# A recurrent mixture-of-experts block on one core: routing in four parts instead of three, a reordered head, one chain for two inverse roots, and a tail in half batches

## The chip, the cores and the metric

The kernel runs on one core of a Trainium2 chip. The metric is the time of one execution on the device in microseconds (us), shorter is better. The core has TensorE (PE in the rows, its weight loads PEld), VectorE (DVE), ScalarE (ACT), GpSimd (POOL) and a queue that issues DMAs (SP).

## The reference

`x` has 16 batches of 512 tokens of 128 channels. Everything is float32.

```python
xn = _layernorm(x)                               # first norm
# s: a gated mixer over time
xm = norm(xn) * gamma + beta                     # a second norm, of xn
g, v = split(xm @ in_w + in_b)                   # 256 channels each
v = causal_dwconv(v, dw_w, 7 taps) + (scan(v, sigmoid(log_decay)) @ mix_w + mix_b)
s = xn + (sigmoid(g) * v) @ out_w + out_b
# f: a mixture of 8 experts, the best 2 for each token
top_vals, top_idx = top_k(xn @ Wr, 2); rw = softmax(top_vals)
f = sum over the 2 experts of rw * (silu(xn @ Wg[e]) * (xn @ Wu[e])) @ Wd[e] / sqrt(12)
return x + s * silu(f)
```

## The kernel before

The 16 batches of four blocks of 128 tokens fall into four stages of 3, 4, 5 and 4 batches (`STAGE_B`). For each token the two experts with the largest logits are chosen, and each token's record (its row of `xn`, the code of its experts, its weights) is scattered by POOL into `sorted_x`, a queue for each expert in HBM. The experts then work through 142 tiles of 128 sorted records; a stage's tiles can only be read when its batches are scattered, and stages begin at tiles 0, 16, 48 and 103 (`TILE0`). 

**The head** is all that comes before tile 0. DVE takes the statistics of x in four chunks of 12, 16, 20 and 16 blocks (`statistics`, `scales`; a chunk's inverse roots come from `inverse_root`, a chain of short instructions each waiting for the last). ACT normalises each batch (`normalise`), PE turns it (`turn`), ACT copies the turned batch out (`keep_turned`), PE multiplies it with the router's weights (`route_logits`). ACT also makes the high parts of the experts' weights (`expert_hi`) and DVE the low parts (`expert_lo`), since a float32 product is made of three products of rounded parts. The order on each engine is the order in which the code is written.

**A route** is the choice of experts and the places in the queues for one or more stages: `choose_first`, `choose_second` (on [128, blocks x 8] values), a count by two products on PE (`count`), `place_first`, `place_last`. ACT then makes the two weights (`weigh`). `ROUTES` says which stages a route covers. `number_tiles`, `find_tiles`, `sum_steps` and `keep_tiles` then find, for a stage, which expert each tile belongs to.

**The loop.** `experts_schedule` runs 18 iterations of eight tiles. In each iteration the mixer's work for one batch is woven in: `mixer_piece(b, n)` on each engine says what is done at slot n, of four slots after each of the eight tiles. The first iterations and the last are written out, those between are a hardware loop. `late_pieces(it, n)` puts the last route and the tile tables beside the tiles of the first iterations, on DVE, after the mixer's piece of the same slot. Of the mixer's pieces on DVE the rows name L1209 (a tap of the convolution), L1216 (the scan), L1239 (the low part of the state, `state_lo`; the second one of an iteration lets PE start `mix`, at piece 8), L1223 and L1234 (the sum with the mixed state and the gate), L1247 (s). L1290 is `x_lo`, L1352 the product of silu(gate) and up, one each per tile.

**POOL** scatters rows of stages 1 to 3 between the quads (four tiles) of the experts' results that it scatters back by `scatter_y`, and adds the output bias for a batch (`add_out_bias`) in every second quad. **The tail**: the last four batches (`FIN_IN` is 12) can only be finished when all tiles are scattered. SP reads both experts' rows of a batch (512 KB), DVE adds them, ACT applies silu, DVE multiplies by s, POOL adds x, SP stores the result.

Of the kernel before, what the change touches and what calls it, by code (L numbers as in the profile page):

```python
# [5 lines left out]
def recurrent_moe_block(nc, x, gamma, beta, in_w, in_b, dw_w, dw_b, log_decay, mix_w, mix_b,  # L6
# [4 lines left out]
    P = 128  # L11
# [22 lines left out]
    ROUTES = ((0,), (1, 2), (3,))  # L34
# [18 lines left out]
    LATE_COUNT = 16  # L53
# [28 lines left out]
    with ctx:  # L82
# [78 lines left out]
        mean, var, var_eps, rstd, nbias, newton, apart = (scratch(NS) for _ in range(7))  # L161
# [9 lines left out]
        late_logits = y01[:, stats_at:stats_at + RT[-1] * E]  # L171
        late_counts = y01[:, stats_at + RT[-1] * E:stats_at + 3 * RT[-1] * E]
        assert 3 * RT[-1] * E <= NS * 6
# [19 lines left out]
        logits = banks[UP]  # L193
# [80 lines left out]
        s_yb = [sem(f"y_rows_loaded_{n}") for n in range(SLOTS)]  # L274
        s_xb = [sem(f"x_back_loaded_{n}") for n in range(SLOTS)]
# [5 lines left out]
        def counts(r):  # L281
            gw = RT[r] * E
            if r == len(ROUTES) - 1:
                return banks[XT][:, P:P + gw], banks[XT][:, P + gw:P + 2 * gw]
            return banks[HT][:, 0:gw], banks[YP][:, 0:gw]
# [19 lines left out]
        def experts_schedule(fori, step):  # L305
# [5 lines left out]
            for it in range(5):  # L311
                iteration(it, True)
            with fori(5, FIN_QUAD // 2) as it:
                iteration(it, False)
# [13 lines left out]
        def hi_of(e):  # L328
            return gu_w[:, e * 4 * HID:e * 4 * HID + 2 * HID]

# [29 lines left out]

        def nth(b):
# [8 lines left out]
        def _(sp):  # L370
# [18 lines left out]
            load_x(0)  # L389
            load_x(1)  # L390
# [18 lines left out]
            for n in range(2, NORM_STEPS):  # L409
# [26 lines left out]
            def y_in(b):  # L436
                n = part_of(b)
                if n == 0:
                    sp.wait_ge(s_ysb, RING_FREE + -(-PT0[1] // QT))
                    if b >= SLOTS:  # L440
# [4 lines left out]
                             .rearrange("(p r) d -> p (r d)", p=P)).then_inc(s_yb[b % SLOTS], 16)  # L445

# [49 lines left out]
            for b in range(FIN_IN, B):  # L496
                y_in(b)
            for b in range(FIN_IN, B):
                result_out(b)
            for n in range(SLOTS):  # L500
                sp.wait_ge(s_out[n], 16 * (B // SLOTS))

        @block.gpsimd
        def _(pool):
# [121 lines left out]
            for q in range(QUADS):  # L626
                s = next((s for s in range(1, NSTAGES) if done < B0[s + 1] * S * TOPK), None)
                if s is not None:
                    left = B0[s + 1] * S * TOPK - done
                    due = (TILE0[s] - (5 if s < NSTAGES - 1 else 21)) // QT  # L630
                    burst = -(-left // max(due - q, 1))
                    for n in range(min(burst, left)):
                        scatter(done)
                        done += 1
# [11 lines left out]
            for b in range(FIN_IN, B):  # L646
                add_x(b)

        @block.scalar
        def _(act):  # L650
            def normalise(b):
                act.wait_ge(s_rn, 1 + next(c for c, (a, n) in enumerate(CHUNKS)
                                           if b * S < a + n))
                for t in range(b * S, b * S + S):
                    last = act.activation(records[:, t, 0:D], records[:, t, 0:D], ACT.Identity,  # L655
                                          scale=rstd[:, t:t + 1], bias=nbias[:, t:t + 1])
# [19 lines left out]
            def normalise_all(first, last):  # L676
                for b in range(first, last + 1):
                    if b < last:
                        normalise(b)
                    if b > first:  # L680
                        keep_turned(b - 1)

            normalise_all(0, 3)
            normalise_all(3, 5)
            act.wait_ge(s_params, 16 * 9)
            act.activation(decay_c, ld_c, ACT.Sigmoid).then_inc(s_dec, 1)
            weigh(0)
            normalise_all(5, 7)
            expert_hi(0)
            expert_hi(1)  # L690
            normalise_all(7, 9)
            expert_hi(2)
            normalise_all(9, 12)
            expert_hi(3)
            expert_hi(4)
            normalise_all(12, 14)
            weigh(1)
            expert_hi(5)
            normalise_all(14, 16)
            act.wait_ge(s_lg, B)  # L700
            act.activation(late_logits, logits[:, ROUTE_B[-2] * S * E:NS * E], ACT.Copy
                           ).then_inc(s_lgl, 1)

            def make_z(b, j):
                if j == 0 and past(b):
                    act.wait_ge(s_zt, b)
                elif j == 0:
                    act.wait_ge(s_xn, B)
                    act.wait_ge(s_n2, 14)
# [70 lines left out]
            expert_hi(E - 2)  # L780
            expert_hi(E - 1)
# [20 lines left out]
            def expert_step(i, k, ends, it):  # L802
                def beside(slot):
                    if mix_beside(it) is not None:
                        mixer_piece(mix_beside(it), 4 * k + slot)
                    if ends and it == 2 and 4 * k + slot == 1:
                        weigh(len(ROUTES) - 1)
# [789 lines left out]
```

## Time and profile before

| | |
|---|---|
| time, median of 3 runs | 670.86 us (670.62 to 671.73) |
| the profiled execution | 671.33 us, its span 669.6 us |
| PE busy | 590.1 us (88%) |
| DVE busy | 517.2 us (77%) |
| ACT busy | 400.7 us (60%) |
| POOL busy | 392.1 us (59%) |
| DMA | 58.34 MB, 87 GB/s over the span |
| chain that ended last | PE 69%, DVE 15%, issue 7%, ACT 4% |

The span runs from the first to the last instruction of the profiled execution; its time is 1.7 us longer than the span. Busy time is what an engine's instructions took. The shares are averages over a head, a loop and a tail with different limits, so they say little of what a change in one of them is worth. "issue" in the chain is time in which the profile shows no wait.

### The profile page before, as it was taken

The page shows a single profiled execution, that of the slowest core. Times are in us where ns is not written, and L with a number is a line of the kernel's source. Part 1 is how long each engine was busy: PE and PEld are TensorE (multiplying, and loading weights), DVE is VectorE, ACT ScalarE, POOL GpSimd, SP SyncE. Part 2 cuts the span into 40 slices and gives each one's busy share as a digit, 9 for nine tenths or more (in the row PEclk, how much of TensorE's full clock was granted, in tenths as well). Part 3 has the DMA queues.
Part 4 walks back from the last instruction along what each step waited for, and adds up shares of the span by engine and source line. Part 5 has one row for each costly group of instructions (what it writes and reads, how often), then busy time and mean ns, then how long its engine had stood idle before and what let it go on. Part 6 is the DMA issues. An engine that isn't in the chain of part 4 may idle for free.

```text
span 669.6 us, 14552 instructions
## 1 busy us (share of the span) xinstructions
PE 590.1 (88%) x3608; PEld 511.1 (76%) x3609; DVE 517.2 (77%) x1132; ACT 400.7 (60%) x893; POOL 392.1 (59%) x356
## 2 busy tenths in 40 slices
PE   2666699897989999999999999999999999999940
PEld 1566578686868788888888888888888878787940
DVE  6886767778797978788887869788787878988513
ACT  4485566465564657576666667575766667564631
POOL 4177556777674757786455657533343345758643
PEclk9999999898999999999999999999999999999985
DMA  8991222121211211221111112111111422546463
GB/s 200 330 249 49 63 57 59 57 73 58 58 57 41 59 49 47 82 65 48 52 48 44 51 49 57 48 40 32 40 32 38 163 65 82 174 138 190 134 195 112
DMA packets 68399, 58.34 MB, mean 87 GB/s; under 512 B 10272, under 2 KB 59552, under 8 KB 68352
## 3 DMA queue, kind: packets, MB, share of 16 engines
q1 hardware_dynamic: 59200, 38.64, 21.1%
q0 software_dynamic: 9152, 19.13, 8.8%
q8 instruction: 23, 0.38, 0.2%
q14 instruction: 24, 0.20, 0.1%
HBM read 33.48 MB, written 24.26 MB: 86 GB/s over the span
## 4 chain that ended last, share of the span: by engine, by line
PE 69%; DVE 15%; issue 7%; ACT 4%; DMA 1%; SPq 1%; POOL 1%; POOLq 0%; DVEq 0%; ACTq 0%
PE bank L1556 15%; PE bank L1378 12%; PE bank L1380 12%; PE bank L1379 12%; PE bank L1546 7%; PE bank L1485 4%; DVE acc_gates L1209 4%; PE bank L1395 2%; DVE work L1352 2%; PE bank L1387 2%; PE bank L1515 2%; DVE vpad L1216 2%; DVE chl L1239 1%; DMA xn<-in_L_attn_x_dram 1%; ACT xn L655 1%
## 5 line engine op out<-in xcount | busy, mean ns | idle before, releaser
L601 POOL DMA_INDIRECT y_tok<-work,to_row x142 | 167.5, 1180 | 160.7 <-ACT work L798 138.0
L562 POOL DMA_INDIRECT sorted_x<-xn,rows x128 | 135.6, 1059 | 58.8 <-issue 52.2
L1209 DVE SCALAR_TENSOR_TENSOR acc_gates<-vpad,params,acc_gates 128x512 f32<-128x512 f32 (+1 forms) x192 | 156.9, 817 | 2.6 <-issue 0.4
L1556 PE MATMUL bank<-dn_w,hid_t 128*128 x1136 | 151.0, 276 | 0.9 <-ACT work L798 0.7
L1556 PEld LDWEIGHTS bank<-dn_w,hid_t 128*128 128x128 f32 x1136 | 138.8, 193 | 1.4 <-issue 1.3
L1378 PE MATMUL bank<-gu_w,xhl 128*128 x284 | 127.3, 448 | 5.6 <-DVE work L1352 2.4
L829 ACT ACTIVATE hid_t<-bank 128x512 f32<-128x512 f32 x142 | 84.6, 596 | 74.0 <-PE bank L1546 73.4
L1352 DVE TENSOR_TENSOR work<-work,bank 128x512 f32<-128x512 f32 x142 | 97.2, 684 | 27.6 <-PE bank L1380 16.0
L1380 PE MATMUL bank<-gu_w,xhl 128*128 x284 | 113.3, 399 | 0.0
L1379 PE MATMUL bank<-gu_w,xhl 128*128 x284 | 112.6, 396 | 0.0
L1290 DVE TENSOR_TENSOR xhl<-bank,xhl 128x128 fp32r<-128x128 f32 x142 | 40.7, 287 | 72.9 <-ACT xhl L789 72.3
L822 ACT ACTIVATE work<-bank 128x512 f32<-128x512 f32 x142 | 84.8, 597 | 13.4 <-PE bank L1380 8.5
L789 ACT ACTIVATE xhl<-bank 128x128 fp32r<-128x128 f32 x142 | 38.9, 274 | 82.3 <-PE bank L1515 82.3
L1546 PE MATMUL bank<-ident,work 128*128 128x128 f32 x568 | 85.5, 273 | 0.0
L1546 PEld LDWEIGHTS bank<-ident,work 128*128 128x128 f32 x568 | 70.5, 141 | 17.4 <-issue 0.6
L1378 PEld LDWEIGHTS bank<-gu_w,xhl 128*128 128x128 f32 x284 | 54.1, 190 | 24.8 <-issue 16.2
L1380 PEld LDWEIGHTS bank<-gu_w,xhl 128*128 128x128 f32 x284 | 54.0, 190 | 12.3
L1379 PEld LDWEIGHTS bank<-gu_w,xhl 128*128 128x128 f32 x284 | 54.6, 192 | 5.9
L798 ACT ACTIVATE work<-bank,w_slot 128x128 f32<-128x128 f32 (+1 forms) x142 | 52.0, 367 | 4.5 <-PE bank L1556 2.8
L1515 PE MATMUL bank<-ident,work 128*128 128x128 f32 x142 | 39.4, 278 | 6.0 <-DVE xhl L1290 5.8
L1216 DVE TENSOR_TENSOR_SCAN vpad<-params,vpad 128x512 f32<-128x512 f32 x32 | 38.9, 1216 | 0.0
L750 ACT ACTIVATE chl<-vpad 128x512 fp32r<-128x512 f32 x32 | 20.1, 627 | 27.1 <-DVE vpad L1216 24.6
(166 smaller groups left out, 907.7 us busy)
## 6 DMA issues: line engine op xcount, KB each, us to landing
work<-sorted_x SPq DMA_DIRECT2D x142, 66.5 KB, 1.9
y<-y_tok SPq DMA_DIRECT2D x12, 512.0 KB, 4.9
xn<-in_L_attn_x_dram SPq DMA_DIRECT2D x8, 512.0 KB, 7.1
y<-in_L_attn_x_dram SPq DMA_DIRECT2D x16, 256.0 KB, 3.2
out_dram<-y SPq DMA_DIRECT2D x16, 256.0 KB, 2.2
y_tok<-work,to_row POOLq DMA_INDIRECT x142
gu_w<-in_L_ffn_Wg_dram SPq DMA_DIRECT2D x8, 256.0 KB, 6.9
gu_w<-in_L_ffn_Wu_dram SPq DMA_DIRECT2D x8, 256.0 KB, 6.5
```

The lines of the kernel that those rows point to most:

```text
L562: pool.indirect_dma_start(sorted_x[part_of(b)], bass.IndirectOffsetOnAxis(ap=rows[:, k, t:t + 1], axis=0), records[:, t, :], None).then_in ...
L601: pool.indirect_dma_start(y_tok[0 if t < PT0[1] else 1], bass.IndirectOffsetOnAxis(ap=to_row[:, t:t + 1], axis=0), y_ring[:, t % RING * D: ...
L822: act.activation(silu_h[:, k % 2, :], banks[GP][:, :], ACT.Silu).then_inc(s_fs, 1)
L829: act.activation(hid_t[:, (k - 1) % 2, :], banks[HT][:, :], ACT.Copy).then_inc(s_fht, 1)
L1209: V.scalar_tensor_tensor(out=a, in0=vpad[:, c, k:k + T], scalar=dww_c[:, c * K + k:c * K + k + 1], in1=a, op0=ALU.mult, op1=ALU.add).then_ ...
L1352: V.tensor_tensor(out=h, in0=h, in1=banks[UP][:, :], op=ALU.mult).then_inc(s_fh, 1)
L1378: mm(out_ps, stat[0], mov[0], start=start, stop=False)
L1379: mm(out_ps, stat[0], mov[1], start=False, stop=False)
L1380: return mm(out_ps, stat[1], mov[0], start=False, stop=stop)
L1515: nc.tensor.transpose(banks[XT][:, 0:P], x_slots[:, k, 0:D], ident[:, :]).then_inc(s_fx, 1)
L1546: last = nc.tensor.transpose(banks[HT][:, n * P:(n + 1) * P], silu_h[:, par, n * P:(n + 1) * P], ident[:, :])
L1556: last = mm(banks[YP][:, 0:D], hid_t[:, par, n * P:(n + 1) * P], dn_w[:, bass.ds(w + n * D, D)], start=(n == 0), stop=(n == HB - 1))
```

## The change

What it does, in six parts:

1. **Four routes.** `ROUTES` becomes `((0,), (1,), (2,), (3,))`. Routes 0 and 1 (12 and 16 blocks) are made in the head, routes 2 and 3 (20 and 16 blocks) beside the tiles: chosen in iterations 1 and 4, counted at tiles 16 and 40, placed in iterations 2 and 5. Before, route 1 covered stages 1 and 2 (36 blocks) in the head, and only the route of stage 3 was late. The tile tables of stages 1, 2 and 3 are made in iterations 0, 3 and 6, at slots 1, 5, 9 and 13 each; seven iterations are written out instead of five.
2. **The order in the head.** PE turns batch b+1 ahead of the logits of batch b across the ends of routes, ACT normalises batch b+1 ahead of copying batch b, all eight `expert_hi` come before the last batches, and the logits of each route get a PSUM bank of their own.
3. **Both inverse roots in one chain.** var + eps for the first norm and the value for the second are put side by side, and each chunk's chain runs on [128, 2 x blocks]. `second_scale` shrinks from 14 instructions to two.
4. **x ahead of the parameters.** SP issues four of the eight loads of x first instead of two.
5. **POOL's scatters by a table.** `rows_by(q)` spreads stage 2 over quads 5 to 9 (8 rows each; before 5 each over quads 2 to 9) and stage 3 over quads 12 to 19 (4 each; before 10 to 17).
6. **The tail in halves.** Each of the last four batches is read, added, put through silu, multiplied and stored in two halves, and DVE adds x in place of POOL.

```diff
-    ROUTES = ((0,), (1, 2), (3,))
+    ROUTES = ((0,), (1,), (2,), (3,))
-    LATE_COUNT = 16
+    LATE_R = 2
+    LATE_COUNT = (16, 40)
+    LATE_T0 = S * ROUTE_B[LATE_R]
+    LATE_ITERS = 7
...
+        ROW_QUADS = ((0, (TILE0[1] - 5) // QT), (5, (TILE0[2] - 5) // QT),
+                     (12, (TILE0[3] - 21) // QT))
...
-            load_x(0)
-            load_x(1)
+            for n in range(4):
+                load_x(n)
...
+            def turned(first, last):
+
+                for b in range(first, last):
+                    normalise(b + 1)
+                    keep_turned(b)
...
             def scales(c):
                 a, n = CHUNKS[c]
                 at_ = slice(a, a + n)
-                inverse_root(scaled, rstd[:, at_], var_eps[:, at_], newton[:, at_])
+                inverse_root(scaled, rstd[:, :, at_], var_eps[:, :, at_], newton[:, :, at_])
...
-            read_tiles(CHUNKS[2][0], CHUNKS[2][0] + 4)
+            read_tiles(CHUNKS[2][0], CHUNKS[2][0] + 12)
             choose_first(0)
             choose_second(0)
             place_first(0)
             place_last(0)
-            statistics(2, 4)
+            statistics(2, 12)
             scales(2)
+            choose_first(1)
+            choose_second(1)
+            place_first(1)
+            place_last(1)
             statistics(3)
             scales(3)
+            second_scale()
             number_tiles(0)
...
+                if it in (0, 3, 6):
+                    s = (0, 3, 6).index(it) + 1
+                    if n == 1:
                         number_tiles(s)
                     elif n == 5:
                         find_tiles(s)
+                    elif n == 9:
+                        sum_steps(s)
                     elif n == 13:
-                        sum_steps(s)
-                    elif n == 17:
                         keep_tiles(s)
+                elif it in (1, 4):
+                    r = (1, 4).index(it) + LATE_R
+                    if n == 5:
+                        choose_first(r)
+                    elif n == 13:
+                        choose_second(r)
+                elif it in (2, 5):
+                    r = (2, 5).index(it) + LATE_R
+                    if n == 1:
+                        copy_late_counts(r)
+                    elif n == 5:
+                        place_first(r)
+                    elif n == 13:
+                        place_last(r)
...
-            for b in range(FIN_IN, B):
-                sum_pairs(b)
-                if b > FIN_IN:
-                    times_s(b - 1)
-            times_s(B - 1)
+            halves = [(b, h) for b in range(FIN_IN, B) for h in range(2)]
+            sum_half(*halves[0])
+            for this, following in zip(halves, halves[1:]):
+                sum_half(*following)
+                result_half(*this)
+            result_half(*halves[-1])
...
+            turn(0)
+            logits_of(0, ROUTE_B[1] - 1)
+            route_logits(ROUTE_B[1] - 1)
+            turn(ROUTE_B[1])
+            logits_of(ROUTE_B[1], ROUTE_B[1] + 1)
+            count(0)
+            bias_product()
+            logits_of(ROUTE_B[1] + 1, ROUTE_B[2] + 1)
+            count(1)
+            logits_of(ROUTE_B[2] + 1, B)
```

How the change moves instructions, at three places. The first is ACT at the end of the head; L655 (after: L689) is `normalise`, L663 (L697) `keep_turned`, L673 (L707) `weigh`, L667 (L701) `expert_hi`, L701 (L748) the copy of the late logits, L711 (L758) z for the mixer. Before:

```order
L673 ACTIVATE xn<-y 128x36 x2
L667 ACTIVATE gu_w<-gu_w 128x1024
L655 ACTIVATE xn<-xn,y 128x128 x8
L663 ACTIVATE vpad<-bank 128x512 x2
L701 ACTIVATE y<-bank 128x128
L667 ACTIVATE gu_w<-gu_w 128x1024 x2
L711 ACTIVATE z<-xn,var_n 128x128 x4
```

And in the changed kernel:

```order
L701 ACTIVATE gu_w<-gu_w 128x1024
L689 ACTIVATE xn<-xn,y 128x128 x4
L697 ACTIVATE vpad<-bank 128x512
L701 ACTIVATE gu_w<-gu_w 128x1024
L689 ACTIVATE xn<-xn,y 128x128 x4
L697 ACTIVATE vpad<-bank 128x512 x2
L748 ACTIVATE y<-bank 128x288
L758 ACTIVATE z<-xn,var_n 128x128 x4
```

The last two parts of the experts' weights now stand ahead of the last batches, and only one copy, of 288 columns instead of 128, stands between the last logits and z.

The second is DVE in the head, at the start of route 1 (L933 before, L982 after; L924 is `expert_lo`, L907 and L959 end a chunk's `scales`). Before:

```order
L874 SCALAR_TENSOR_TENSOR var_n<-y,var_n 128x64
L924 TENSOR_TENSOR gu_w<-gu_w 128x1024 x2
L933 TENSOR_REDUCE y<-bank 128x36
L934 TENSOR_TENSOR y<-bank,y 128x288
L936 TENSOR_TENSOR y<-y,params 128x288
```

And in the changed kernel, with the end of the same route:

```order
L959 TENSOR_TENSOR y<-y 128x20
L982 TENSOR_REDUCE y<-bank 128x16
L983 TENSOR_TENSOR y<-bank,y 128x128
L985 TENSOR_TENSOR y<-y,params 128x128
...
L1083 TENSOR_REDUCE y<-y 128x16 x2
L1085 CAST rows<-y 128x2x16
L929 BN_STATS y<-xn 128x6 x16
L936 TENSOR_TENSOR y<-y 128x16
```

Route 1 moved from behind all statistics and the second norm to between chunks 2 and 3, and the statistics of chunk 3 now wait behind it.

The third is DVE in iteration 3, where the table of stage 2 is made (L1097, L1100 and L1105 to L1114 before; L1146, L1149 and L1154 to L1163 after), around the second L1239 (L1278). Before:

```order
L1097 TENSOR_TENSOR y<-y 128x935
L1100 TENSOR_REDUCE y<-y 128x55
L1239 TENSOR_TENSOR chl<-vpad,chl 128x512
L1290 TENSOR_TENSOR xhl<-bank,xhl 128x128
L1209 SCALAR_TENSOR_TENSOR acc_gates<-vpad,params,acc_gates 128x512
L1352 TENSOR_TENSOR work<-work,bank 128x512
L1105 TENSOR_TENSOR y<-y,tile_no 128x55
L1107 TENSOR_SCALAR tile_row<-y 128x55
L1109 TENSOR_SCALAR y<-y 128x55
L1112 TENSOR_SCALAR tile_expert<-y 128x55
L1114 TENSOR_SCALAR tile_code<-tile_expert 128x55
```

And in the changed kernel:

```order
L1154 TENSOR_TENSOR y<-y,tile_no 128x55
L1156 TENSOR_SCALAR tile_row<-y 128x55
L1158 TENSOR_SCALAR y<-y 128x55
L1161 TENSOR_SCALAR tile_expert<-y 128x55
L1163 TENSOR_SCALAR tile_code<-tile_expert 128x55
L1278 TENSOR_TENSOR chl<-vpad,chl 128x512
L1323 TENSOR_TENSOR xhl<-bank,xhl 128x128
```

`keep_tiles`, five instructions, moved from behind the second `state_lo` to ahead of it. Iterations 4 and 5 get the pieces that iterations 1 and 2 have, in the same slots.

## Rows read from the trace of the kernel before

**Rows 1.** Stretches: length, busy time (instructions) of each engine, PE clock, DMA share, GB/s

```profile
81.55:106.89 25.34, 23.27 (x125) 18.90 (x125) 15.74 (x47) 15.48 (x35) 14.75 (x15) 1.00 0.20 55
106.89:142.36 35.47, 33.14 (x199) 28.23 (x198) 26.84 (x59) 20.16 (x46) 26.52 (x26) 0.95 0.22 64
142.36:179.38 37.02, 33.42 (x200) 28.12 (x199) 28.84 (x60) 22.36 (x49) 27.45 (x25) 0.95 0.20 59
179.38:214.84 35.46, 32.41 (x199) 26.88 (x198) 30.15 (x66) 19.81 (x45) 22.24 (x19) 1.00 0.17 50
214.84:248.52 33.68, 32.36 (x199) 26.86 (x198) 28.34 (x66) 19.80 (x45) 21.32 (x19) 1.00 0.19 54
309.86:493.88 184.02, 183.72 (x1178) 160.33 (x1177) 149.76 (x276) 121.15 (x270) 96.47 (x82) 1.00 0.16 45
```

**Rows 2.** Timeline of DVE, head: start, duration, line, what, [idle before <-releaser]

```profile
14.67 2.63 DVE L881 BATCH_NORM_STATS2 y<-xn 128x6 f32<-128x128 f32 x12 [2.71 <-DMA xn<-in_L_attn_x_dram]
...
18.33 1.24 DVE L898 SCALAR_TENSOR_TENSOR y<-y 128x16 f32<-128x16 f32 x1
...
23.10 0.26 DVE L933 TENSOR_REDUCE y<-bank 128x12 f32<-128x96 f32 x1
...
30.42 3.18 DVE L881 BATCH_NORM_STATS2 y<-xn 128x6 f32<-128x128 f32 x16
...
37.47 3.18 DVE L881 BATCH_NORM_STATS2 y<-xn 128x6 f32<-128x128 f32 x16
...
58.47 0.46 DVE L933 TENSOR_REDUCE y<-bank 128x36 f32<-128x288 f32 x1 [3.92 <-PE bank L1395]
```

**Rows 3.** Timeline of PE, head

```profile
51.67 1.09 PE L1387 MATMUL bank<-ident,xn 128*128 128x128 f32 x4
...
54.12 1.09 PE L1387 MATMUL bank<-ident,xn 128*128 128x128 f32 x4
55.01 3.42 PE L1395 MATMUL bank<-route_w,vpad 128*128 128x8 f32 x16
```

**Rows 4.** Timeline of ACT, head

```profile
33.10 3.18 ACT L655 ACTIVATE xn<-xn,y 128x128 f32<-128x128 f32 x8
...
77.26 0.28 ACT L701 ACTIVATE y<-bank 128x128 f32<-128x128 f32 x1 [2.62 <-PE bank L1395]
```

**Rows 5.** Timeline of POOL, a mixer weight in the head, a scattered row in iteration 2

```profile
18.27 1.27 POOL L545 TENSOR_TENSOR mixw<-acc_gates,mixw 128x512 fp32r<-128x512 f32 x1
...
163.35 0.96 POOL L562 DMA_INDIRECT sorted_x<-xn,rows  x1 [0.31 <-issue]
```

**Rows 6.** Timeline of DVE, second half of a choice in iteration 1

```profile
124.75 0.28 DVE L933 TENSOR_REDUCE y<-y 128x16 f32<-128x128 f32 x1
...
126.97 0.68 DVE L1239 TENSOR_TENSOR chl<-vpad,chl 128x512 fp32r<-128x512 f32 x1
```

**Rows 7.** Timeline of DVE, iteration 3, and the first one without late pieces after 309.86

```profile
201.02 0.69 DVE L1239 TENSOR_TENSOR chl<-vpad,chl 128x512 fp32r<-128x512 f32 x1
...
203.09 0.21 DVE L1105 TENSOR_TENSOR y<-y,tile_no 128x55 int32<-128x55 f32 x1
...
326.39 0.68 DVE L1239 TENSOR_TENSOR chl<-vpad,chl 128x512 fp32r<-128x512 f32 x1
```

**Rows 8.** Timelines of ACT and DVE, iteration 2, after the late weights

```profile
150.63 1.28 ACT L822 ACT_TABLE_LOAD   x1
...
152.56 0.69 DVE L1352 TENSOR_TENSOR work<-work,bank 128x512 f32<-128x512 f32 x1 [1.22 <-ACT work L822]
```

**Rows 9.** Timelines of SP, DVE and POOL, tail

```profile
648.12 1.76 SPq L443 DMA_DIRECT2D dn_w<-y_tok  x4
...
651.77 0.69 DVE L1277 TENSOR_TENSOR dn_w<-dn_w 128x512 f32<-128x512 f32 x1 [10.87 <-DMA dn_w<-y_tok]
653.04 0.69 DVE L1277 TENSOR_TENSOR dn_w<-dn_w 128x512 f32<-128x512 f32 x1 [0.57 <-DMA dn_w<-y_tok]
...
659.04 2.86 POOL L617 TENSOR_TENSOR y<-y,dn_w 128x512 f32<-128x512 f32 x2 [0.63 <-DVE dn_w L1283]
```

More of the change, by code:

```diff
@@ L309, in iteration @@
                     step(it * 8 + k, k, ends, it)
-            for it in range(5):
+            for it in range(LATE_ITERS):
                 iteration(it, True)
-            with fori(5, FIN_QUAD // 2) as it:
+            with fori(LATE_ITERS, FIN_QUAD // 2) as it:
                 iteration(it, False)
@@ L329, in hi_of, with rows_by @@
             return gu_w[:, e * 4 * HID:e * 4 * HID + 2 * HID]
+        ROW_QUADS = ((0, (TILE0[1] - 5) // QT), (5, (TILE0[2] - 5) // QT),
+                     (12, (TILE0[3] - 21) // QT))
+        def rows_by(q):
+            n = B0[1] * S * TOPK
+            for s, (first, end) in enumerate(ROW_QUADS, 1):
+                share = min(max(q + 1 - first, 0), end - first)
+                n += -(-STAGE_B[s] * S * TOPK * share // (end - first))
+            return n
         def is_batch(b):
@@ L408, in _ @@
                          out_w.rearrange("(c p) n -> p c n", p=P)).then_inc(s_mixraw, 16)
-            for n in range(2, NORM_STEPS):
+            for n in range(4, NORM_STEPS):
                 load_x(n)
@@ L626, in _ @@
             for q in range(QUADS):
[L627 to L634, printed above, removed]
+                for n in range(done, rows_by(q)):
+                    scatter(n)
+                done = max(done, rows_by(q))
                 if q % 2 == 1 and q // 2 < B:
@@ L836, in _ @@
             for b in range(FIN_IN, B):
-                final_silu(b)
+                for h in range(2):
+                    act.wait_ge(s_f0[-1], half_nth(b, h))
+                    v = half(y_rows(b), h)[:, :, 0, :]
+                    act.activation(v, v, ACT.Silu).then_inc(s_fsi[-1], 1)
         @block.vector
@@ L1155, in _ @@
             keep_tiles(0)
[L1156 to L1163 removed]
+            for e in range(E):
                 expert_lo(e)
@@ L1392, in route_logits @@
                 pe.wait_ge(s_xte, b + 1)
+                r = min(LATE_R, next(r for r in range(len(ROUTES)) if b < ROUTE_B[r + 1]))
                 for j in range(S):
                     t = b * S + j
-                    last = mm(logits[:, t * E:(t + 1) * E], xn_t[b % 2][:, j * P:(j + 1) * P],
+                    last = mm(logits[r][:, t * E:(t + 1) * E],
+                              xn_t[b % 2][:, j * P:(j + 1) * P],
                               route_w[:, :], start=True, stop=True)
                 last.then_inc(s_lg, 1)
-            def turn_all(first, last):
-                for b in range(first, last + 1):
-                    if b < last:
-                        turn(b)
-                    if b > first:
-                        route_logits(b - 1)
             def count(r):
@@ L1425, in bias_product, with logits_of @@
                 last.then_inc(s_bmm, 1)
-            for r in range(len(ROUTES) - 1):
-                turn_all(ROUTE_B[r], ROUTE_B[r + 1])
-                count(r)
-                if r == 0:
-                    bias_product()
-            turn_all(ROUTE_B[-2], B)
+            def logits_of(first, last):
+                for b in range(first, last):
+                    if b + 1 < B:
+                        turn(b + 1)
+                    route_logits(b)
+            turn(0)
[8 more added lines that the diff above has]
+            logits_of(ROUTE_B[2] + 1, B)
             def z_turn(b):
```

191 lines of the change are left out of this document (97 added, 94 removed).

## The prediction

> **What bounds the kernel now.** I read the stretches first, then the timelines of the engines inside them. The span of 669.6 us has three parts. The head ends at 81.55, when tile 0 is turned. The loop runs in iterations of eight tiles, each bounded by the start of the turn of its first tile [rows 1]; it ends near 643. The tail is the last four batches, to 669.6.
>
> In [rows 1] compare the lengths. The stretch 309.86:493.88 is six iterations without late pieces: 184.02 / 6 = 30.67 us each, PE busy in 183.72 of 184.02. So an iteration that carries nothing extra is bound by PE. Iterations 1 to 4 take 35.47, 37.02, 35.46 and 33.68: 4.8, 6.35, 4.8 and 3.0 more, 19.0 in all. PE is the engine that idles there, and DVE has more to do. [rows 7] show why: in the plain iteration the second L1239, which lets PE start mixing, begins at 326.39, 16.5 us into it; in iteration 3 at 201.02, 21.6 us in, 5.1 late. The iteration is 4.8 longer. DVE is in arrears from the first tile until that instruction, so whatever is put ahead of it lengthens the iteration almost one for one. Behind it there is room: `keep_tiles`, which starts at 203.09, cost nothing that can be seen.
>
> In the head the limit changes hands. DVE waits 2.71 us for x at 14.67 [rows 2], PE waits for batches that ACT can't normalise yet, and route 1 starts only at 58.47 because it needs the logits of 12 batches [rows 2]. Behind the last logits ACT still copies, makes two experts' high parts and z: from 77.26 [rows 4] to tile 0 at 81.55 [rows 1].
>
> **The head, worked out.** Prices: a block's statistics 0.2 us (3.18 for 16), a chunk's chain 3.87 for 20 blocks (30.42 + 3.18 = 33.60, to 37.47), a route of 12 blocks 7.3 (23.10 to 30.42, with its wait for PE) [rows 2]; normalising a batch 1.6 [rows 4]; turning one and making the logits of one on PE 2.45 (51.67 to 54.12), logits alone 1.6 (3.42 for two batches, overlapped) [rows 3]. Widening the chains to both roots adds four instructions in all and 4 to 20 columns to each of the others, 0.2 us a chunk.
>
> - DVE is done with chunk 0 at 11.3. x is there, since four loads go first, so 16 blocks and a chain of about 4.9 (as before from 17.3 to 22.2, its stretched instruction of 1.24 at 18.33 included) end at 19.5; without the change 22.2.
> - 12 blocks: 21.9. Route 0: 29.2. 8 blocks and chain: 30.8 + 4.1 = 34.9.
> - Batch 7 belongs to that chunk. ACT normalises it by 36.6, PE turns it and makes the logits of batch 6 by 39.3: this is the new wait, DVE stands for 4.4 us.
> - Route 1 with 16 blocks takes 8.0 (some 22 instructions, each 0.03 longer): 47.3. 16 blocks, 50.5. Chain, 54.4.
> - ACT normalises batch 12 by 56.1. From there PE has four turns and five logits: 4 x 2.45 + 1.6 = 11.4, so the last logits end at 67.5 and reach ACT at 67.7.
> - Before, 4.3 us lay between the start of ACT's copy and tile 0 (77.26 to 81.55), 1.9 of them two high parts that are now made earlier; the copy is 0.2 longer: 2.6. Tile 0 at 70.3.
>
> I add 0.8 for POOL. It prepares the mixer's weights in six instructions just then, and DVE's instruction of 1.24 at 18.33 [rows 2] is one that stood while POOL's of 1.27 at 18.27 worked [rows 5]; the chain now lies fully in that stretch. **Tile 0 at 71.1, head -10.4.** Bounds: -11.2 without that, -8.5 if three such instructions are held (3 x 1.1, less 0.8 and 0.6 of slack). The weights' low parts end at about 68.4 on DVE and POOL's first scatters at about 62, both in time.
>
> **Iteration 0, -1.5.** The table of stage 1 stood at slots 0, 1, 2 and 4, while the pipe was filling; spread to 1, 5, 9 and 13 it fits beside tiles that keep DVE busy for 15.74 of 25.34 [rows 1]. Bounds 0 and -2.5.
>
> **Iterations 1 to 6, +13.2.** Prices from [rows 1, 6, 7].
> - Route 2 has 20 blocks where iterations 1 and 2 had 16. An instruction of 128 columns starts each 0.325 and takes 0.28 [rows 6]; 160 columns add 0.035. 12 instructions of choosing, and some 12 of copying and placing: +0.4 and +0.4.
> - Iteration 3: `keep_tiles`, five instructions of 0.21 [rows 7], now stands ahead of the second L1239: +1.1 (0 to 1.1).
> - Iteration 4 exchanges the table of stage 3, 3.0, for the choice of route 3, which was 4.8 in iteration 1: +1.8 if it costs the same. The half choice in [rows 6] takes 2.22, the whole 4.2; iteration 1 also had 1.3 us of matmuls at half clock after PE's wait, which isn't sure to come again (its clock reads 0.95 [rows 1]). I take +1.2 (0.7 to 1.8).
> - Iteration 5 had nothing and gets copy and placement: +6.35 as in iteration 2. In it ACT loads a table for sigmoid and another for silu, and DVE stands 1.22 for the second [rows 8]. Bounds 4.3 (the DVE work alone) and 6.7.
> - Iteration 6 had nothing and gets the table of stage 3, 3.0, with `keep_tiles` in the bad place, +0.9, less 0.15: +3.75 (3.0 to 4.1).
>
> 0.4 + 0.4 + 1.1 + 1.2 + 6.35 + 3.75 = 13.2; bounds 8.8 to 14.5. Together: what leaves the head as 20 blocks of route 1 comes back beside the tiles, and there it is just as exposed.
>
> The Trainium skill, "ScalarE: Activation LUTs", What ACT_TABLE_LOAD costs, speaks against the second late route: each switch costs the load of about 1283 ns and a drain, 2.66 us in all. The load agrees with the 1.28 of [rows 8]; by the page iteration 5 would pay 5.3 us on ACT for its two switches, estimated, and the term would be near 8 rather than 6.35.
>
> **POOL**, at nothing. A scatter is 0.96 and 0.31 of issue [rows 5]. Eight rows a quad and four results are 12 x 1.27 us = 15.2, and some 1.3 for the bias in every second quad, beside quads of 15.3 us (30.67 / 2) or more, up to 18.5 where pieces are late [rows 1]. If that cover is gone, tile 48 comes late; see the third rival. The unrolled iterations 5 and 6 do the work of rolled ones, at nothing.
>
> **The tail, -1.6.** The first 512 KB land at 651.77 and the next 1.27 later [rows 9], so a half lands 0.64 earlier, at 651.1. DVE then does three instructions a half. One of 512 columns takes 0.69, one of 128 0.28, so 256 take 0.42, and start every 0.34 where they don't wait; the addition waits for the product, +0.1. 8 x (0.34 x 3 + 0.1) = 9.0, and 0.35 for the first silu: 660.5. Before, POOL's last addition ended at 661.9 (659.04 + 2.86) [rows 9]. The last store is half as long: 0.2. Bounds: 8.1 without any waits gives -2.6, 24 x 0.42 gives -0.5. Eight reads are issued in 3.5 us (1.76 for four), less than their landing takes.
>
> **Sum**: -10.4 - 1.5 + 13.2 - 1.6 = -0.3 on the profiled 671.33, 671.0. The median of the runs is 0.47 lower than that execution: **670.5 us**. Its own range, from the bounds taken together loosely, is 668 to 673.
>
> **Rivals.** What a measurement of this kernel can tell from no change is about 0.2%, 1.3 us.
> - *The late work is cheaper than where it was measured* (faster). Iterations 1 and 2 of before also start the mixer's pipe; if iterations 4 and 5 pay only DVE's instructions (3.7 and 4.3) and iterations 3 and 6 still hide `keep_tiles`, the loop's term is 8.8 to 9.5: 670.5 - 4.0 = 666.5. For it: a late DVE instruction costs slightly less than its length. Against: iterations 3 and 4 of before paid in full, with the mixer long running.
> - *PE's clock rises in the head* (faster). From 49 to 58 us PE ran without a gap, and its transposes still started only every 0.24 us (four in 1.09 [rows 3]): that is the lower of the clock's two levels, 1.2 GHz. PE is denser in the new head. At the upper level, 2.4 GHz, a turn and logits fall from 2.45 to about 1.3, and DVE's chain takes over: 3 us, 667.5. The Trainium skill, "TensorE: Matmul & The Clock Gate", The HAM clock gate, says that sustained matmul activity releases the clock; by that rule this stretch should have been fast already, and the trace doesn't agree.
> - *POOL's weights hold DVE's chain in the head* (slower). Before, only the end of chunk 1's chain met POOL's six instructions of up to 1.27; now it all lies there. If each holds one of DVE's for 1.1, that is 6.6, less the 0.8 counted and 0.6 of slack ahead of PE: +5.2, 675.7. Three held give +1.9; from there on this decides. For it: the chain is 11 dependent short instructions. Against: before, one of them was held fully, and the rest by tenths.
> - *POOL falls behind in quads 5 to 9* (slower). Quad 9 carries 8 rows and 8 blank rows ahead of its results, 16 x 1.27 = 20.3. They can start with the result of tile 35, nine tiles (40 us at 4.4) ahead of the turn of tile 48, which can't be loaded before they land. That leaves some 14 us for landing and loads; only arrears above that are paid. 40 rows 0.3 longer each, 12 us, still fit. A pile of 17 would give +3, 673.5.
> - *The head doesn't get shorter*, so that the change doesn't do what it says: PE still stands for batch 12 until DVE has made route 1. With the logits of batch 6 late by 5 us the gain halves, 675. The order of the rows gives no reason.
>
> **How the numbers follow.** Forecast 0.44, rivals in order 0.19, 0.10, 0.12, 0.03, 0.04; 0.08 elsewhere. The forecast's own range is three quarters within 0.2% of before, and the rest even. Faster 0.06 + 0.19 + 0.10 + 0.03 = 0.38; slower 0.05 + 0.12 + 0.03 + 0.04 + 0.04 = 0.28; same 0.33 + 0.01 = 0.34. Leaving out 2 in 10, the range is 666.0 to 674.5.
>
> **What will show it.** Tile 0's turn at 70 to 72. DVE idle for 4 us for the logits of batch 6 near 35 to 39. Iterations 1 to 6 at 35.9, 37.4, 36.6, 34.9, 36.8, 34.5. DVE's last addition 9 to 10 us after the first one of the tail. The prediction is wrong if iterations 4 to 6 stay under 33, or if tile 0 comes before 69 or after 74.

## The result, and where the profile after differs

The changed kernel takes 667.5 us (median of three runs; a fourth, disturbed one of 1941.8 us is left out) against 671.1: ratio 0.9946, 95% interval 0.9929 to 0.9962. The profiled execution took 667.49, its span is 665.4 (669.6 before). I had forecast 670.5, no change, in a range of 666.0 to 674.5.

| | before | forecast | after |
|---|---|---|---|
| tile 0 turned | 81.55 | 71.1 | 71.95 |
| iteration 0 | 25.34 | 23.8 | 23.86 |
| iterations 1 to 6 | 202.97 | 216.2 | 214.84 |
| six later iterations | 184.02 | 184.02 | 184.25 |
| tile 141 turned to span's end | 33.9 | 32.3 | 28.7 |

Each row but the last is within 1.4 us of the forecast, and the turn of tile 141 came at +1.0 us where the sum had +1.3. The gain over the forecast is in the last row. The stretches answering to [rows 1], changed kernel (span, then busy time and count of each engine, the granted clock, DMA):

```profile
71.95:95.81 23.86, 23.00 (x124) 19.05 (x124) 15.52 (x47) 15.36 (x35) 16.59 (x17) 1.00 0.24 68
95.81:130.11 34.30, 31.68 (x198) 26.86 (x197) 27.39 (x59) 20.18 (x46) 25.78 (x26) 1.00 0.22 65
130.11:166.00 35.89, 32.38 (x200) 27.14 (x199) 27.86 (x60) 22.34 (x49) 12.78 (x11) 1.00 0.12 35
166.00:203.59 37.59, 33.57 (x198) 27.66 (x197) 30.34 (x66) 19.80 (x45) 28.44 (x25) 0.95 0.21 58
203.59:238.43 34.84, 31.70 (x199) 26.76 (x198) 27.94 (x59) 19.80 (x45) 27.03 (x25) 1.00 0.22 64
238.43:276.83 38.40, 33.97 (x200) 28.60 (x199) 29.69 (x60) 22.20 (x49) 26.62 (x24) 0.96 0.19 56
276.83:310.65 33.82, 31.73 (x198) 26.89 (x197) 27.44 (x66) 19.80 (x45) 16.37 (x14) 1.00 0.15 43
310.65:494.90 184.25, 183.46 (x1178) 160.39 (x1177) 149.81 (x276) 121.14 (x270) 104.17 (x89) 1.00 0.18 48
```

Iterations 1, 2 and 3 missed their forecasts by -1.6, -1.5 and +1.0, and of the first four iterations in just these the clock column changed: 0.95 before and 1.00 now in 1 and 2, 1.00 before and 0.95 now in 3. Iteration 5 (+1.6) has 0.96, close to the 0.95 of the iteration by which I had priced it. There one small DVE instruction of `place_last` took 1.56, where in iteration 2 it took 0.18, while POOL added the bias (in experiments 3, 5, 6 and 9, with the same code there, it took 1.55 beside the same addition each time):

```profile
259.96 1.56 DVE L1085 CAST rows<-y 128x32 uint32<-128x32 f32 x1
```

```profile
260.27 1.20 POOL L631 TENSOR_TENSOR xn<-xn,out_bias 128x512 f32<-128x512 f32 x1
```

Right behind it stands the second `state_lo`, and PE waited 2.57 for that, against 1.49 in iteration 2:

```profile
152.94 0.50 PE L1432 MATMUL bank<-chl,mixw 128*128 128x512 f32 x1 [1.49 <-DVE chl L1278]
...
262.17 0.50 PE L1432 MATMUL bank<-chl,mixw 128*128 128x512 f32 x1 [2.57 <-DVE chl L1278]
```

The tail against [rows 9]. DVE first (start, duration, and in brackets what it waited for): its first addition of a half's two rows, the fourth such addition, and the last addition of x:

```profile
651.85 0.42 DVE L1406 TENSOR_TENSOR dn_w<-dn_w 128x256 f32<-128x256 f32 x1 [9.97 <-DMA dn_w<-y_tok]
...
656.19 0.43 DVE L1406 TENSOR_TENSOR dn_w<-dn_w 128x256 f32<-128x256 f32 x1 [1.19 <-DMA dn_w<-y_tok]
...
662.72 0.43 DVE L1418 TENSOR_TENSOR y<-y,dn_w 128x256 f32<-128x256 f32 x1
```

The last addition ends at 663.15. Before, POOL's ended at 661.90 [rows 9], although tile 141 was turned only 1.0 us earlier in that kernel. So the computation of the tail did not become shorter. What follows it did: 2.25 us to the span's end instead of 7.7. What the engines do there stands among the sequencers' instructions of the program's end (a q behind the engine's name; count, duration in ns three times, start). The kernel before:

```profile
L82 ACTq DRAIN  x1: 657/657/657, 657.3 to 657.3; - x1
L82 DVEq DRAIN  x1: 1616/1616/1616, 658.0 to 658.0; - x1
L82 POOLq DRAIN  x1: 9735/9735/9735, 659.6 to 659.6; - x1
L82 SPq COMPARE_BRANCH  x1: 38/38/38, 664.2 to 664.2; - x1
```

The changed kernel:

```profile
L86 POOLq DRAIN  x1: 8622/8622/8622, 646.7 to 646.7; - x1
L86 ACTq DRAIN  x1: 446/446/446, 661.5 to 661.5; - x1
L86 DVEq DRAIN  x1: 439/439/439, 662.8 to 662.8; - x1
L86 SPq COMPARE_BRANCH  x1: 38/38/38, 665.0 to 665.0; - x1
```

And SP's waits of the kernel before name it (total, times, longest):

```profile
SPq L82 <- PEq L82: 5.2, 1, 5.2
```

SP passes its branch when the last store is waited for. Before, that was 664.2, and POOL's DRAIN ran until 659.6 + 9.7 = 669.3. After, POOL's DRAIN begins behind its last scatter and is over at 655.3; the last store (665.0) ends the program. In both, the DRAIN ends 7.4 us behind POOL's last instruction (661.90 and 647.90).

The head went nearly as worked out. The new wait, for the logits of batch 6, was 4.40 where I had said 4.4. The row of DVE, then PE's turns behind chunk 3's scales:

```profile
40.70 0.29 DVE L982 TENSOR_REDUCE y<-bank 128x16 f32<-128x128 f32 x1 [4.40 <-PE bank L1450]
```

```profile
57.57 1.11 PE L1441 MATMUL bank<-ident,xn 128*128 128x128 f32 x4 [4.20 <-ACT xn L689]
```

Four transposes still take 1.11 us, the 1.2 GHz level of [rows 3]: the rival that PE's clock rises in the head fell.

### The profile page after: what moved, and what is told of

It reads as the page before. It is cut to its first block, busy times and chain, and to the rows that moved or that the text cites. A ratio compares the mean times of both kernels' runs of the same rounds, so it can differ in the third digit from the quotient of the medians.

```text
span 665.4 us, 14421 instructions
## 1 busy us (share of the span) xinstructions
PE 591.7 (89%) x3610; PEld 511.6 (77%) x3611; DVE 519.5 (78%) x1165; ACT 402.9 (61%) x901; POOL 386.0 (58%) x352
## 4 chain that ended last, share of the span: by engine, by line
PE 66%; DVE 21%; issue 5%; ACT 4%; DMA 2%; SPq 0%; DVEq 0%; POOL 0%; ACTq 0%; POOLq 0%
PE bank L1616 14%; PE bank L1432 12%; PE bank L1434 11%; PE bank L1433 11%; PE bank L1606 7%; DVE acc_gates L1248 5%; PE bank L1545 4%; DVE work L1385 2%; DVE vpad L1255 2%; PE bank L1450 2%; PE bank L1575 2%; PE bank L1441 2%; DVE chl L1278 2%; ACT xn L689 1%; ACT work L867 1%
## 5 line engine op out<-in xcount | busy, mean ns | idle before, releaser
L642 POOL DMA_INDIRECT y_tok<-work,to_row x142 | 165.6, 1166 | 167.7 <-ACT work L843 142.8
L603 POOL DMA_INDIRECT sorted_x<-xn,rows x128 | 138.3, 1081 | 49.1 <-issue 38.1
```

The lines of the kernel that those rows point to most:

```text
L603: pool.indirect_dma_start(sorted_x[part_of(b)], bass.IndirectOffsetOnAxis(ap=rows[:, k, t:t + 1], axis=0), records[:, t, :], None).then_in ...
L642: pool.indirect_dma_start(y_tok[0 if t < PT0[1] else 1], bass.IndirectOffsetOnAxis(ap=to_row[:, t:t + 1], axis=0), y_ring[:, t % RING * D: ...
```

## Experiments

"Last part" below is the time from the turn of tile 141 to the span's end: 33.9 before, 28.7 in the changed kernel. Each experiment is compared by such stretches of its profiled execution, and its ratio is to the kernel before.

**1. The tail alone.** The kernel before with part 6.

> The kernel before with part 6 alone (the tail in halves, x added on DVE). Theory D: the kernel before ends with POOL's own DRAIN, 9.74 us long, which is finished 7.5 us after POOL's last addition (661.90 to 669.4) and outlasts the last store; in the changed kernel POOL's last work is its last scatter, its DRAIN of 8.62 us ends at 655.4 under the tail's other work, and the last store (665.0) ends the span. Then all of the gain is here: loop as before (tile 141's turn 1.0 earlier than in the changed kernel), span 664.4, 5.2 under before, time 666.1 (ratio 0.992). Rival H: the gain comes from the routes and the head, and the tail gives the 1.6 of my sum: span 668.0, time 669.7 (ratio 0.998).

Span 661.2, last part 27.9, ratio 0.9928 (0.990 to 0.9956). The tail alone gives as much as the whole change, so parts 1 to 5 together gave nothing, as my sum had it (-10.4 - 1.5 + 13.2). The span came out 3.2 lower than expected: iteration 1 took 33.88 at a clock of 1.00, where the same code had taken 35.47 at 0.95, iteration 2 was 0.45 shorter, and the last part was 0.8 shorter than the changed kernel's, since behind the first half DVE waited at most 0.37 for one there and not 1.19.

**2. Whole batches, x added by DVE.**

```diff
-            for b in range(FIN_IN, B):
-                add_x(b)                    # POOL
+            for b in range(FIN_IN, B):      # DVE: add, multiply, add x
+                if b + 1 < B:
+                    sum_pairs(b + 1)
+                result(b)
```

> The kernel before, whole batches as before, but x of the last four batches is added by DVE, so POOL's last work is its last scatter. Theory D: only POOL's place in the tail counts, not the halves. DVE has 12 instructions of 0.69 and the wait for the first silu, about 9.5 us from 651.8, ends at 661.3, the last store of 256 KB some 2.7 later: span 664.3, 5.3 under before. Rival S (the smaller transfers give the gain): then whole batches keep the old end, span 668 to 669.6.

Span 660.8, last part 27.4, ratio 0.9899 (0.9869 to 0.993). POOL's place gives all of it; the halves take 0.4 back. The last addition came 24.7 us behind tile 141's turn, 1.5 earlier than POOL's 26.2 of before, and the other 5.0 of the 6.5 are behind it. DVE's rows say how: a half's period is 1.20 us, 2.40 for a batch (experiment 1), a whole batch's 2.00 (experiment 2).

```profile
654.37 0.42 DVE L1397 TENSOR_TENSOR dn_w<-dn_w 128x256 f32<-128x256 f32 x1
...
655.57 0.42 DVE L1397 TENSOR_TENSOR dn_w<-dn_w 128x256 f32<-128x256 f32 x1
```

```profile
652.65 0.68 DVE L1275 TENSOR_TENSOR dn_w<-dn_w 128x512 f32<-128x512 f32 x1
...
654.65 0.68 DVE L1275 TENSOR_TENSOR dn_w<-dn_w 128x512 f32<-128x512 f32 x1
```

**3. POOL last again.** The changed kernel, and behind DVE's last addition one tiny POOL instruction for which nobody waits.

```diff
             assert done == B * S * TOPK
+            pool.wait_ge(s_fin[-1], 2 * (B - FIN_IN))
+            nc.gpsimd.memset(blank[:, 0, 0:1], 0.0).then_inc(s_blank, 1)
```

> The changed kernel with one memset of one element a partition on POOL behind DVE's last addition; nothing waits for it. Theory D: POOL's DRAIN begins again only then and takes 7.5 us: last addition at 663.2, memset to 663.4, end at about 671.0, 5.6 over the changed kernel (ratio to the kernel before 1.002). Rival: the end of the program isn't POOL's, span 665.4 as in the changed kernel.

Span 671.0, last part 33.1, ratio 1.0047 (1.0028 to 1.0065). The store was waited for at 665.1, as without it, and the DRAIN alone made the rest:

```profile
L86 POOLq DRAIN  x1: 7565/7565/7565, 663.2 to 663.2; - x1
L86 SPq COMPARE_BRANCH  x1: 38/38/38, 665.1 to 665.1; - x1
```

With 1 and 2 this shows the cause of the gain. POOL taken out of the tail shortens the last part by 6.0 to 6.5 us (5.2 in the changed kernel, whose DVE waited 1.19 for a half), POOL put back with next to no work lengthens it by 4.4; against its own last store it is 5.5 (671.0, where the 0.4 that the changed kernel needs behind its store would give 665.5). It also shows the clock's share. In iteration 1 the code of experiment 3 is that of the changed kernel and PE's wait for the second `state_lo` is the same, 1.91 and 1.89 us. In the changed kernel the products behind it stay at the upper level of 2.4 GHz, one each 0.23 us; here they fall to 1.2 GHz, one each 0.43, for some 3 us, and the iteration takes 35.85 instead of 34.30. The changed kernel, then experiment 3:

```profile
117.05 0.50 PE L1432 MATMUL bank<-chl,mixw 128*128 128x512 f32 x1 [1.91 <-DVE chl L1278]
117.39 0.40 PE L1433 MATMUL bank<-chl,mixw 128*128 128x512 f32 x1
117.62 0.40 PE L1434 MATMUL bank<-chl,mixw 128*128 128x512 f32 x1
```

```profile
117.01 0.71 PE L1434 MATMUL bank<-chl,mixw 128*128 128x512 f32 x1 [1.89 <-DVE chl L1280]
117.51 0.63 PE L1435 MATMUL bank<-chl,mixw 128*128 128x512 f32 x1
117.94 0.63 PE L1436 MATMUL bank<-chl,mixw 128*128 128x512 f32 x1
```

**4. The late pieces behind the second `state_lo`.** Choice and placement at slots 17 and 25, tables at 17, 21, 25, 29.

```diff
-                    if n == 5:
+                    if n == 17:
                         choose_first(r)
-                    elif n == 13:
+                    elif n == 25:
                         choose_second(r)
```

> The changed kernel with the late pieces on DVE behind the second state_lo of their iteration: choices at slots 17 and 25 (were 5 and 13), placement at 17 and 25 (5 and 13), the tables of stages 2 and 3 at 17, 21, 25 and 29 (1, 5, 9 and 13); iteration 0 and the copy of the counts stay. My theory of the loop: what stands ahead of the second state_lo lengthens the iteration one for one, what stands behind it is free as long as DVE's idle time there (about 5 us in a plain iteration) holds it. Iterations 1 to 6 take 30.6 us more than plain ones in the changed kernel (214.84 to 184.2); with 4.3 us or less behind, I expect 5 to 10 of it to stay: span 640 to 645, ratio about 0.96. Rival W: DVE's work is paid wherever it stands, since every tile needs x_lo and the product from it: span 663 to 666. Between them: pieces of 2.1 us stand in front of an x_lo that PE needs within the tile, half is paid: 650 to 655.

Span 643.7, ratio 0.9639 (0.9612 to 0.9667). Iterations 1 to 6: 30.44, 31.96, 31.40, 30.78, 34.77, 32.70, together 192.05, 22.8 less, and the clock is 1.00 in all. Above the six later iterations of the changed kernel (184.25) the same DVE work costs 7.8 there instead of 30.6, and 4.1 of the 7.8 are in iteration 5. Iteration 1 with its whole choice is as short as a plain one. Iteration 5 stayed long for another reason, PE's wait ahead of tile 48, which ends it:

```profile
255.98 0.33 PE L1571 MATMUL bank<-ident,work 128*128 128x128 f32 x1 [2.69 <-DMA work<-sorted_x]
```

Stage 2's rows came late. POOL could start them only when the placement was done, 158.83, and then worked with hardly a pause until tile 48:

```profile
158.83 0.96 POOL L603 DMA_INDIRECT sorted_x<-xn,rows  x1 [2.58 <-issue]
```

So my rival that POOL falls behind is real, but only once the placement is later.

**5. Chunk 3 ahead of route 1 in the head.**

```diff
             scales(2)
+            statistics(3)
+            scales(3)
             choose_first(1)
```

> The changed kernel with statistics(3) and scales(3) ahead of route 1 in the head (count(1) and weigh(1) moved behind batches 10 and 9 for it). Theory: in the new head DVE stands 4.4 us for the logits of batch 6 and PE 4.2 for batch 12, because chunk 3 waits behind route 1. With chunk 3 first DVE ends scales(3) at about 43.5 (55.8 in the changed kernel), PE turns batches 7 to 15 without a wait for ACT's scales: 9 x 2.45 from 39 gives the last logits at 61 to 62, and tile 0 at 64 to 66 instead of 71.95; span 658 to 660. Rival: another engine is as late as PE was (DVE's route and low parts, POOL's first scatters that now end at 62, ACT's high parts), and tile 0 stays at 70 or later, span 664 to 665.

Tile 0 at 70.03, only 1.9 earlier; ratio 0.9914 (0.9891 to 0.9938), span 664.2. The rival held, in two places. PE's batches came every 2.97 us instead of 2.45, each waiting for ACT, so that the turn of z ended only at 69.5. And then tile 0 waited for its records. PE's first and last such turn and tile 0, then POOL's scatters of stage 0:

```profile
50.51 1.12 PE L1440 MATMUL bank<-ident,xn 128*128 128x128 f32 x4 [1.82 <-ACT xn L689]
...
62.38 1.11 PE L1440 MATMUL bank<-ident,xn 128*128 128x128 f32 x4 [0.35 <-ACT xn L689]
...
70.03 0.47 PE L1574 MATMUL bank<-ident,work 128*128 128x128 f32 x1 [0.55 <-DMA work<-sorted_x]
```

```profile
58.72 1.96 POOL L603 DMA_INDIRECT sorted_x<-xn,rows  x1 [0.30 <-issue]
60.98 1.97 POOL L603 DMA_INDIRECT sorted_x<-xn,rows  x1 [0.30 <-issue]
63.26 1.97 POOL L603 DMA_INDIRECT sorted_x<-xn,rows  x1 [0.30 <-issue]
```

These three scatters of POOL take 1.96 and 1.97 while DVE makes the low parts of the weights (56.35 to 65.52); the first one beside them, at 57.35, took 1.06, and those before 0.96 to 1.03.

**6. Two loads of x ahead of the parameters** (part 4 undone).

> The changed kernel without part 4: two loads of x ahead of the parameters, as before. By my sum DVE again waits for x ahead of chunk 1 and is done with its scales 2 to 3 us later than at 18.8, which the whole chain behind it inherits: tile 0 at 74, span 667.5 to 668. Rival: the parameters land 1.5 us earlier and PE, which bounds the head, starts 1.5 us earlier, so that it comes out even or 1 us ahead: span 664.5 to 665.5.

Tile 0 at 73.47, 1.5 later: DVE waited 2.14 for x again, at 14.35, and that PE's first turn came 1.25 earlier (13.26 against 14.51) did not make up for it. Ratio 0.9985 (0.9971 to 0.9999), span 669.0: beside the 1.5, iterations 1 and 4 fell to a clock of 0.95 (35.89 and 36.43 instead of 34.30 and 34.84).

**7. Three routes in the new order.** Route 1 of 36 blocks stands behind chunk 3, tile 0's table and four low parts.

```diff
-    ROUTES = ((0,), (1,), (2,), (3,))
+    ROUTES = ((0,), (1, 2), (3,))
```

> Parts 2, 3, 4 and 6 with the three routes of before: route 1 of 36 blocks is made in the head behind chunk 3, tile 0's table and four low parts, the table of stage 1 in iteration 0 at slots 1, 5, 9 and 13, the others in iterations 3 and 4 as before, stage 2's rows over quads 2 to 9. Theory: the head's gain is from the order, not from the shorter route, and the fourth route is what costs 12 us in the loop. Then tile 0 is turned at 70 to 72 (bound by route 1, 4 low parts and the last logits), iterations 0 to 6 take 24 and 203 as before, and the span is about 654, 11 under the changed kernel. Rival: only a short route 1 allows the short head, tile 0 at 78 to 80, span 662 to 664.

Tile 0 at 74.15, 2 later than expected, iteration 0 as in the changed kernel (23.94) and iterations 1 to 6 as before (203.03), span 655.5, ratio 0.9763 (0.9744 to 0.9782). Of the 9.6 that the head got shorter, 7.4 are there with three routes; the shorter route 1 is worth the other 2.2 and costs 11.8 in the loop.

**8. Experiments 4 and 5 together**, `place_last` at slot 21 and `weigh` at slot 19 instead of 1.

> The changed kernel with the late pieces behind the second state_lo, as in the run with the pieces behind but with place_last at slot 21 instead of 25; with weigh of routes 2 and 3 at slot 19 instead of slot 1; and with chunk 3 ahead of route 1 in the head. In the run with the pieces behind, PE stood 2.69 us for stage 2's rows at tile 48, since POOL's first rows of that stage waited until 158.8 for the placement, and DVE stood 1.22 in iterations 2 and 5 for the silu that followed ACT's load of the sigmoid table. Expected from its span of 643.7: 2.7 less for tile 48, 1 to 2.5 less for weigh, and what the head gives (6 to 8 by theory): span 631 to 634, ratio 0.945. Rival: POOL is the bound of stage 2 whatever the placement, tile 48 stays late by as much as the head gets shorter, span 636 to 640.

Span 644.0, ratio 0.9605 (0.9577 to 0.9632): no gain over experiment 4, and above both the expectation and its rival. The wait at tile 48 is gone, as expected, but iterations 2 and 5 take 34.81 and 37.23: the two pieces and ACT's table load now stand ahead of the second gate (L1268), for which PE waits. The waits of iteration 5 (total, times, longest):

```profile
PE bank L1427 <- DVE gated L1268: 3.4, 1, 3.4
```

**9. `keep_tiles` alone at slot 17** in iterations 3 and 6.

> The changed kernel with keep_tiles of iterations 3 and 6 at slot 17, behind the second state_lo, instead of 13, ahead of it; nothing else. It prices my rule at its smallest piece: five instructions of 0.21, one for one. Expected: iteration 3 at 36.5 (37.59 in the changed kernel), iteration 6 at 32.8 (33.82), span 663.3. Rival: the pieces' place matters only in bulk, iterations within 0.3 of the changed kernel's and the span at 665. A gain above 3 would say that the shorter wait of PE also saves its fall to the lower clock.

Iteration 6: 32.89, 0.93 less, one for one. Iteration 3: 37.29, only 0.3 less where 1.1 was expected, although `state_lo` came 1.14 earlier in it (21.76 after the iteration's start instead of 22.90): PE had already been held 1.87 at an `x_lo`, and was still at the lower clock there. Ratio 0.9932 (0.9906 to 0.9958); the span of 666.8 is one of two falls of the clock more (iterations 1 and 4).

**10. Routes 2 and 3 an iteration earlier.** Chosen in 0 and 3, placed in 1 and 4, pieces behind, chunk 3 first, whole batches with x added by DVE.

> The pieces behind the second state_lo, and routes 2 and 3 an iteration earlier: chosen in iterations 0 and 3, placed in 1 and 4, their tables in 2 and 5, stage 2's rows over quads 4 to 9; chunk 3 ahead of route 1 in the head; the tail in whole batches with x added by DVE. Theory: POOL was the bound of stage 2 in the run with the pieces behind (2.69 us at tile 48, after 92 us of scatters without a pause), because its rows could not start before 158.8; starting 30 us earlier that wait is gone, and each iteration with late pieces takes 30.5 to 32. From 643.7: 2.7 for tile 48, 1.5 for its catching up, 1.9 for the head (70.03 against 71.95), 0.4 for the tail: span 636 to 638. Rival: iteration 0 can't hold the choice beside the table of stage 1 (DVE 15.5 of 24 us busy, 4.3 more) and grows by 3 to 4: span 640 to 641.

639.3 us, span 637.9, ratio 0.953 (0.9508 to 0.9552), the fastest of all. Iterations 0 to 6: 23.92, 32.52, 30.97, 31.86, 31.99, 31.46, 30.99; no wait at tile 48, and iteration 0 held the choice for nothing.

**11. Three routes, pieces behind.**

> The kernel with three routes in the new head and its late pieces behind the second state_lo (17 and 25; the tables 17, 21, 25 and 29). It asks whether the fourth route is worth anything once late pieces cost little. Iterations 1 to 4 took 35.47, 37.02, 35.44 and 33.72 in the kernel with three routes; by the rule they take 30.5, 32, 31.4 and 30.8 now, 17 less: span 638 to 640, against 643.7 with four routes: then the shorter route 1 brings nothing at all. Rival: with pieces behind, POOL's later rows or the added work in fewer iterations keep it at 645 or more.

643.2 us, span 642.9, ratio 0.9587 (0.9565 to 0.9609). Tile 0 at 73.71, iterations 1 to 4 take 30.45, 32.31, 32.06 and 31.86, where the rule gave 30.5, 32, 31.4 and 30.8. The span is 3 to 5 us above what I expected: these iterations took 2.0 more together, iteration 5 took 1.3 more than in experiment 7 (31.71 against 30.45), and the stretch from the end of the six later iterations to tile 141 took 1.6 more (143.4 against 141.8). Why is open. In this comparison the fourth route brings nothing: the profiled spans are 642.9 with three routes and 643.7 with four, and over all runs three routes are 3.2 us faster (643.2 against 646.3, the intervals of their ratios apart). The four of experiment 10, placed an iteration earlier, with chunk 3 first and another tail, are faster than both.

## Why the prediction was right where it was, and wrong

- **Head, -10.4: -9.6.** Right in its mechanism. No instruction of chunk 1's chain was held by POOL for more than 0.65, the wait for batch 6 was exact; and PE stood another 4.20 for batch 12. My chain ran 1.4 to 1.5 too early (end of chunk 2's scales 36.3, not 34.9; the turn of batch 12 at 57.6, not 56.1), and the 0.8 added for POOL covered half of that.
- **Iteration 0, -1.5: -1.48.** Right.
- **Iterations 1 to 6, +13.2: +11.9.** Right in sum, by errors that cancel. I had taken iterations 1 and 2 of before as they were, with a fall of the clock in each, and iteration 3 without one. Experiment 3 shows the fall to be worth 1.55 and to come or not in the same code. In iteration 5 it was DVE's instruction held beside POOL's addition. The Trainium skill, "TensorE: Matmul & The Clock Gate", The HAM clock gate, says that the count of matmuls at the lower clock at a kernel's start differs from run to run of the same kernel. Here it is a fall in the middle of the loop that came in one execution and not in another.
- **The other price for iteration 5, near 8, with a drain beside each table load.** By length it was closer (38.40 against 30.42 before is 8.0), and that is luck. Iteration 2 has the same two loads and took 35.89, and ACT's rows show no drain: in iteration 5 the instruction ahead of the second load ends at 246.68, the load starts at 246.70, and the next instruction starts as it ends.

```profile
246.30 0.38 ACT L843 ACTIVATE work<-bank,w_slot 128x128 f32<-128x128 f32 x1
246.70 1.28 ACT L867 ACT_TABLE_LOAD   x1
247.99 0.60 ACT L867 ACTIVATE work<-bank 128x512 f32<-128x512 f32 x1
```

- **The rule "ahead of the second `state_lo` one for one, behind it room"** was right, and worth far more than the change: 22.8 us in experiment 4. It is coarse where PE already stands elsewhere (experiment 9).
- **The tail, -1.6: -5.2.** This is the step that failed. I said DVE would be done 1.4 earlier than POOL had been. By tile 141's turn it was done 0.25 later (26.45 against 26.2): its instructions took 11.3 in all where I had said 9.4, since it waited 1.19 for a half, and each half took 1.20 where I had said 1.12. And I let the program end with the last store. I moved work off POOL and counted what it costs DVE, but not that POOL's DRAIN, which ends 7.4 us behind its last instruction, was the last thing in the chain. The row that showed it, a wait of 5.2 us at the end of the program, was in the trace of before. The Trainium skill, "VectorE: DVE Perf Modes", The DRAIN you can't avoid, gives about 12 ns for the DRAINs that the runtime puts ahead of and behind a kernel. Those in these rows stand on a line of the kernel itself (L82, L86), and took 0.44 to 1.62 us on DVE and ACT and 7.57 to 9.74 on POOL, so that figure would not have priced them.
- **Rivals.** That the late work in iterations 4 and 5 is cheaper than where it was measured fell: 34.84 and 38.40, nothing under 33. PE's clock did not rise in the head. POOL's weights held DVE by 0.65 at most. POOL behind in quads 5 to 9 did not happen in this kernel. And the head did get shorter.

I had forecast no change, and the time fell by 0.5%, beyond its interval. The miss is 3.0 us on the medians. Of the 3.9 by which the change of the span differs from the sum (-4.2 against -0.3), 3.6 is the tail. The range held the time only because it reached down for rivals that did not happen.

## What to carry to other kernels

Look at what ends the program before costing a tail: an engine that drains slowly should have its last work early. A piece of late work has its price from the place, not from its length; find the instruction that the bounding engine waits for in each iteration, and put the piece behind it. When an iteration is used as a price, look at its clock first.

## What the runs showed of the hardware

- POOL's DRAIN ended 7.4 to 7.5 us behind its last instruction in eleven of the thirteen traces, whether that was a scatter (647.90 to 655.3), an addition (661.90 to 669.3) or a memset of one element a partition (663.34 to 670.8), and 8.1 behind it in experiments 7 and 11 (last scatter over at 638.22 and 625.71, DRAIN at 646.3 and 633.8). The memset stood 14 us behind the last scatter, so the DRAIN's length is not the landing of that scatter. What it waits for stays open; a program without scatters wasn't tried.
- After a wait of PE of 1.9 us the clock fell in one execution and not in another of the same code, and the fall cost 1.55 us. The 17 runs of the kernel before beside the first experiments go from 668.8 to 674.6, mean clock 0.981 and 0.973.
- A scatter of POOL took 0.96 us alone, and 1.96 to 1.97 (three of four) beside DVE's 1024-column subtractions.
